# Expert layer: weights split by GpSimd during the attention stage, logits in the normalisation, 16-bit halves of rows and hidden layer, three tiles in flight

## The diff under test

- GpSimd splits both expert weights (up and down) into 16-bit halves, in place, during the narrow attention: one half-expert after every second head pair of batches 1 to 6, 24 in all, three operations each. The buffers have one spare expert in front so that the halves can be written where raw weights were already used.
- The router's logits are computed inside the layer normalisation's block.
- The normalised rows are split into halves before they are stored to DRAM; gathered rows are pairs of halves, turned by two 16-bit transposes and copied by one ScalarE operation.
- The hidden layer is split too (ScalarE hi, VectorE lo), and the down product is nine 16-bit products in place of three in float32.
- Tile j's down product follows tile j+2's up product, not tile j+1's.

```diff
 class Weights:
     def load(self, sp):
         for name, buf in self.buf.items():
-            sp.dma_start(buf[:], self.A[name]).then_inc(self.arrived, 16)
+            sp.dma_start(buf[:, 1:, :] if name in self.spare else buf[:], self.A[name]).then_inc(self.arrived, 16)
...
 def layernorm
+                if router:
+                    pe.wait_ge(router.weights.arrived, router.weights.all)
+                    for t in range(NT):
+                        if t % 4 == 0:
+                            pe.wait_ge(xnt_ready, NT // 4 * n + t // 4 + 1)
+                        ins = router.logits(pe, xnT, t)
+                    ins.then_inc(router.full, 1)
...
 def narrow_attention, gpsimd: batch(b, first, last), for p in range(NP)
                         if p % 2 == 0 and not (last and p >= NP - 4):
                             place_queries(NG * b + p // 2 + 2)
+                        if halves and 1 <= b <= 6 and p % 2 == 1:
+                            halves.one(pool, 4 * (b - 1) + p // 2)
...
+class Halves:
+    def __init__(self, nc, ctx, weights):
+        m = Stage(nc, ctx, "eh")
+        self.weights = weights
+        self.raw = [weights.buf["e_w1"], weights.buf["e_w2"]]
+        self.up, self.down = [w[:, :, :].bitcast(F16) for w in self.raw]
...
+    def one(self, pool, n):
+        e, pair = n // 2, (self.up, self.down)[n % 2]
+        w = self.raw[n % 2][:, e + 1, :]
+        size = 2 * HRT if n % 2 == 0 else RC * D
+        hi, lo = pair[:, e, 0:size], pair[:, e, size:2 * size]
+        if n == 0:
+            pool.wait_ge(self.weights.arrived, self.weights.all)
+        pool.tensor_scalar(w, w, SPLIT, None, ALU.mult).then_inc(self.scaled, 1)
+        pool.wait_ge(self.scaled, n + 1)
+        pool.tensor_copy(hi, w).then_inc(self.hi, 1)
+        pool.wait_ge(self.hi, n + 1)
+        pool.tensor_tensor(lo, w, hi, ALU.subtract).then_inc(self.split, 1)
+
+class Router:
...
+    def logits(self, pe, xnT, t):
+        return pe.matmul(self.bank[:, 1, t * NE:(t + 1) * NE], xnT[:, t * P:(t + 1) * P],
+                         self.weights.buf["e_wr"][:, :], start=True, stop=True)
...
 def experts, sync
-                sp.dma_start(tokens.rearrange("(t p) d -> p t d", p=P), xn[:, :, :]).then_inc(tokens_out, 16)
+                sp.wait_ge(rows_lo_ready, 1)
+                sp.dma_start(tokens.rearrange("(t p) d -> p t d", p=P),
+                             xr[:, :, :, :].rearrange("p t h d -> p t (h d)")).then_inc(tokens_out, 16)
...
 gpsimd
-                for e in range(NE):
-                    keep_lo(e)
...
 tensor: turn(j)
-                        pe.wait_ge(x_lo, j - 1)
-                    pe.transpose(pt[:, j % 2, 0:P], xs[:, j % XRING, :], ident[:, :]).then_inc(turned, 1)
+                        pe.wait_ge(rows_kept, j - 1)
+                    for h in range(2):
+                        ins = pe.transpose(pt[:, j % 2, h * P:(h + 1) * P], xs[:, j % XRING, h * D:(h + 1) * D],
+                                           ident_h[:, :])
+                    ins.then_inc(turned, 1)
...
 down(j)
-                    pe.wait_ge(up_kept, up_unit(j) + 1)
+                    pe.wait_ge(h_lo, j + 1)
...
                     for c in range(RC):
-                        ins = pe.matmul(py[:, y % 2, 0:D], hidden[:, j % 2, c, :], w2[:, bass.ds(e, 1), c, :],
-                                        start=(c == 0), stop=(c == RC - 1))
+                        acc, cols = py[:, y % 2, 0:D], slice(c * P, (c + 1) * P)
+                        hi = down_w[:, bass.ds(e, 1), c * D:(c + 1) * D]
+                        lo = down_w[:, bass.ds(e, 1), (RC + c) * D:(RC + c + 1) * D]
+                        pe.matmul(acc, hh[:, j % 2, cols], hi, start=(c == 0), stop=False)
+                        pe.matmul(acc, hl[:, j % 2, cols], hi, start=False, stop=False)
+                        ins = pe.matmul(acc, hh[:, j % 2, cols], lo, start=False, stop=(c == RC - 1))
...
                 pe.wait_ge(expert_ready, 1)
-                which = [pe.value_load(expert[0:1, j:j + 1], min_val=0, max_val=NE - 1) for j in range(2)]
-                pe.wait_ge(w_split, NE)
+                which = [pe.value_load(expert[0:1, 0:1], min_val=0, max_val=NE - 1)]
+                pe.wait_ge(halves.split, halves.all)
                 turn(0)
-                turn(1)
-                up(0)
-                pe.wait_ge(put_ready, 1)
-                for j in range(TILES):
-                    if j + 2 < TILES:
-                        which.append(pe.value_load(expert[0:1, j + 2:j + 3], min_val=0, max_val=NE - 1))
-                        turn(j + 2)
+                for j in range(TILES + 2):
                     if j + 1 < TILES:
-                        up(j + 1)
-                    if j + 1 in SHARED_AT:
+                        which.append(pe.value_load(expert[0:1, j + 1:j + 2], min_val=0, max_val=NE - 1))
+                        turn(j + 1)
+                    if j < TILES:
+                        up(j)
+                    if j in SHARED_AT:
                         for c in range(SC):
-                            up_shared(SHARED_AT.index(j + 1), c)
-                    down(j)
-                    if j in SHARED_AT:
-                        down_shared(SHARED_AT.index(j))
+                            up_shared(SHARED_AT.index(j), c)
+                    if j == 2:
+                        pe.wait_ge(put_ready, 1)
+                    if j >= 2:
+                        down(j - 2)
+                    if j - 1 in SHARED_AT:
+                        down_shared(SHARED_AT.index(j - 1))
...
 scalar
+                def keep_rows(j):
...
+                    act.activation(xst[:, j % 2, :, :].rearrange("d h q -> d (h q)"), pt[:, j % 2, 0:2 * P],
+                                   ACT.Copy).then_inc(rows_kept, 1)
+                def hidden_hi(j):
+                    act.wait_ge(up_kept, up_unit(j) + 1)
...
+                    act.activation(hh[:, j % 2, :], hidden[:, j % 2, :], ACT.Copy, scale=1.0 / SPLIT).then_inc(h_hi, 1)
...
                 act.wait_ge(weights.arrived, weights.all)
-                for e in range(NE):
-                    act.activation(wh[:, e, :], w1[:, e, :], ACT.Copy, scale=SPLIT).then_inc(w_hi, 1)
-                    act.wait_ge(w_hi, e + 1)
-                    act.activation(w1[:, e, :], w1[:, e, :], ACT.Copy, scale=SPLIT).then_inc(w_scaled, 1)
+                act.activation(xr[:, :, 0, :], xn[:, :, :], ACT.Copy, scale=SPLIT).then_inc(rows_hi_ready, 1)
...
 vector
                 dve.tensor_scalar(gate_u[:, :], gate, UNSPLIT, None, ALU.mult).then_inc(b_scaled, 1)
+                dve.wait_ge(rows_hi_ready, 1)
+                dve.scalar_tensor_tensor(xr[:, :, 1, :], xn[:, :, :], SPLIT, xr[:, :, 0, :], ALU.mult,
+                                         ALU.subtract).then_inc(rows_lo_ready, 1)
...
+                def hidden_lo(j):
+                    dve.wait_ge(h_hi, j + 1)
+                    dve.scalar_tensor_tensor(hl[:, j % 2, :], hidden[:, j % 2, :], 1.0 / SPLIT, hh[:, j % 2, :],
+                                             ALU.mult, ALU.subtract).then_inc(h_lo, 1)
...
-                dve.wait_ge(hi_ready, 2)
-                dve.scalar_tensor_tensor(xl[:, :], xnT[:, :], SPLIT, xh[:, :], ALU.mult,
-                                         ALU.subtract).then_inc(lo_ready, 1)
...
+                for j in range(TILES + 2):
+                    if j < TILES:
+                        hide(j)
...
+                    if 1 <= j <= TILES:
+                        hidden_lo(j - 1)
+                    if j >= 2:
+                        keep_y(j - 2)
...
                     if j == 0:
+                        dve.wait_ge(hi_ready, 2)
+                        dve.scalar_tensor_tensor(xl[:, :], xnT[:, :], SPLIT, xh[:, :], ALU.mult,
+                                                 ALU.subtract).then_inc(lo_ready, 1)
```

More of the change, by code:

```diff
@@ L82, with __init__ @@
 class Weights:
-    def __init__(self, nc, ctx, A, tag, shapes):
+    def __init__(self, nc, ctx, A, tag, shapes, spare=()):
         m = Stage(nc, ctx, tag)
+        self.spare = spare
         self.A = A
@@ L108, in __init__, with layernorm @@
         self.stat_ready = m.sem("stat_ready")
-def layernorm(nc, n, signals, x, xn, xnT, ident, *weights, folding=None):
+def layernorm(nc, n, signals, x, xn, xnT, ident, *weights, folding=None, router=None):
     with ExitStack() as ctx:
@@ L1224, in narrow_weights, with narrow_attention @@
         "n_lows": [P, 2], "n_fold": [P, 2 * VD]})
-def narrow_attention(nc, A, x, xnT, bias, gate, ident, weights, *later):
+def narrow_attention(nc, A, x, xnT, bias, gate, ident, weights, halves):
     MAXIMA = 2 * TB * NC
@@ L1381, in _ @@
                 sp.dma_start(ctxT[:, 1, :], A["ctxT"][1]).then_inc(ctxT_in, 16)
-                for w in later:
-                    w.load(sp)
+                if halves:
+                    halves.weights.load(sp)
                 for b in range(NB - 2):
```

(137 more changed lines are left out.)

5 lines of the change are left out of this document (removed).

## What the kernel has to compute

```python
def ffn(x, Ws1, bs1, Ws2, bs2, We1, be1, We2, be2, Wr, br):      # D=128, E=12 experts
    geglu = lambda h: (lambda a, g: a * gelu(g))(*split(h, 2))
    xf = x.reshape(-1, D)                                        # 2048 tokens
    ys = geglu(xf @ Ws1 + bs1) @ Ws2 + bs2                       # shared expert, width 256
    logits = (xf @ Wr + br) / 1.5
    top_val, top_idx = top_k(logits, 2)
    w = einsum('nke,nk->ne', one_hot(top_idx, E), softmax(top_val))
    act = geglu(einsum('nd,edh->enh', xf, We1) + be1)            # each expert: width 384
    yE = einsum('enh,ehd->end', act, We2) + be2
    return ys + einsum('end,ne->nd', yE, w)
```

## The kernel as it stood

| what | value |
|---|---|
| median time | 3163.83 us |
| the profiled execution's own time | 3160.83 us |
| its span | 3159.1 us |
| PE, PEld busy | 2847.9, 1526.9 us |
| DVE, ACT, POOL busy | 2373.1, 1875.2, 395.7 us |
| last attention output added to x | 2943.9 us |
| expert block begins | 2955.8 us |
| first tile's transpose | 2999.2 us |
| last scatter issued | 3140.4 us |

### Its profile

How to read it: one execution, slowest core, us unless ns; L and a number is a source line. 1 busy time by engine, 2 the same in 40 slices (tenths; PEclk the granted TensorE clock), 3 DMA queues, 4 the chain that set the end, 5 groups by cost and what they waited for, 6 DMA issues and landing times. The chain is left out here.

```text
span 3159.1 us, 58846 instructions
## 1 busy us (share of the span) xinstructions
PE 2847.9 (90%) x17020; PEld 1526.9 (48%) x17020; DVE 2373.1 (75%) x5021; ACT 1875.2 (59%) x3471; POOL 395.7 (13%) x456
## 2 busy tenths in 40 slices
PE   3799999999999999999988888599999999999496
PEld 2155454555545455555466666344433434443265
DVE  3788888888888888885555655488887887888554
ACT  1077676777768677779833433156665665666542
POOL 1200202010020201000011111110000000000364
PEclk7599999999999999999979988699999999999698
DMA  2100000000000000000000000020000000000012
GB/s 77 64 6 0 17 0 17 1 14 5 0 17 0 18 1 9 1 0 1 0 1 1 1 1 1 20 113 6 9 9 2 9 10 5 7 2 1 16 41 72
DMA packets 16882, 45.49 MB, mean 14 GB/s; under 512 B 3711, under 2 KB 10208, under 8 KB 15537
## 3 DMA queue, kind: packets, MB, share of 16 engines
q1 hardware_dynamic: 13874, 36.68, 3.4%
q0 software_dynamic: 2752, 5.64, 0.7%
HBM read 37.33 MB, written 4.92 MB: 13 GB/s over the span
## 5 line engine op out<-in xcount | busy, mean ns | idle before, releaser
L597 ACT ACTIVATE wa_prob<-wa_banks,wa_lift 128x512 f32<-128x512 f32 (+1 forms) x832 | 576.6, 693 | 287.4 <-DVE wa_prob_lo L671 194.1
L671 DVE TENSOR_TENSOR wa_prob_lo<-wa_prob,wa_prob_hi 128x512 f16<-128x512 f32 (+1 forms) x832 | 626.5, 755 | 99.0 <-ACT wa_prob_hi L597 98.0
L597 ACT ACTIVATE wa_prob_hi<-wa_banks,wa_lift 128x512 f16<-128x512 f32 (+1 forms) x832 | 577.2, 694 | 0.0
L1676 DVE TENSOR_REDUCE na_mx<-na_helper 128x1 f32<-128x401 f32 x1024 | 533.4, 568 | 50.4 <-PE na_helper L1462 36.1
L632 DVE TENSOR_REDUCE wa_mx<-wa_banks 128x401 f32 (+1 forms) x896 | 489.7, 570 | 77.1 <-PE wa_banks L450 75.2
L1612 ACT ACTIVATE na_prob<-na_scores 128x512 f32<-128x512 f32 (+1 forms) x832 | 443.5, 601 | 82.1 <-PE na_scores L1522 80.4
L1462 PE MATMUL na_helper<-na_k,na_q 128*128 128x401 f16 x1024 | 333.4, 343 | 6.2 <-DVE na_qc L1650 1.6
L468 PE MATMUL wa_banks<-wa_q_hi,wa_ctx_hi 97*128 (+3 forms) x832 | 320.5, 385 | 10.9 <-DMA wa_q_hi<-wa_shift 7.2
L478 PE MATMUL wa_pacc<-wa_prob_lo,wa_rows_hi 128*97 128x512 f16 (+1 forms) x832 | 317.9, 382 | 11.1 <-DVE wa_prob_lo L671 11.1
L531 PE MATMUL wa_pacc<-wa_prob_hi,wa_rows_hi 128*97 128x512 f16 (+1 forms) x832 | 320.5, 385 | 0.2
L469 PE MATMUL wa_banks<-wa_q_lo,wa_ctx_hi 96*128 (+3 forms) x832 | 319.0, 383 | 0.0
(11 more groups left out here) (285 smaller groups left out, 3967.2 us busy)
## 6 DMA issues: line engine op xcount, KB each, us to landing
wa_ctx_rows<-ctx_rows SPq DMA_DIRECT2D x8, 630.5 KB, 4.5
wa_ctxT<-ctxT SPq DMA_DIRECT2D x8, 606.6 KB
na_ctxT<-ctxT SPq DMA_DIRECT2D x8, 606.6 KB
ew_e_w<-e_w SPq DMA_DIRECT2D x1, 4608.0 KB, 20.8
ew_e_w<-e_w SPq DMA_DIRECT2D x1, 2304.0 KB, 27.4
ex_y_tokens<-ex_made SPq DMA_DIRECT2D x8, 256.0 KB, 5.1
all_x<-x SPq DMA_DIRECT2D x1, 1024.0 KB, 8.3
rw_r_wq<-r_wq SPq DMA_DIRECT2D x1, 1024.0 KB
```

Source lines behind the costliest of these rows:

```text
L597: ins = act.activation(out, scores[0:keys(t), score_slot(t, par), :], ACT.Exp, scale=UNSPLIT, bias=lift[0:keys(t), :])
L671: dve.tensor_tensor(prob_lo[ks, prob_slot(t), :], prob[ks, prob_slot(t, WRING), :], prob_hi[ks, prob_slot(t), :], ALU.subtract).then_inc(l ...
L1676: dve.tensor_reduce(mx[:, p % 2, k:k + 1], helper[:, bank, 0:w], AX_X, ALU.max).then_inc(freed, 1)
```

## Expected

VectorE's routing chain, then TensorE's loop of 43 tiles, were taken to set the expert stage's length. -9.6 - 2.2 + 3.8 - 9 - 1 + 1.2 = about -17 us gave 3147 us, between 3138 and 3157.

## Timing with the edit

Run time stayed within half a per cent, up by 0.38%.

3173.59 us against 3160.75 us (medians): ratio 1.0038, 95% interval 1.003 to 1.0046. The change makes the kernel slower by about 12.8 us. (3160.75 is the median of 20 runs of the kernel before; the 3163.83 further up was that of the first three.) The profiled execution took 3175.2 us, its span 3173.5.

A forecast was written before the change was run, and what follows sets the result against it.

The forecast's parts named there:

- the start of the stage: Expert stage before its loop: -9.6 us from VectorE's stretched operations, -2.2 from the first gather, +3.8 from logits and rows' halves.
- GpSimd's split is hidden in the attention stage: Attention stage: GpSimd's weight split, some 80 us in 24 slots, adds no time, as VectorE's reductions there read PSUM.
- the loop: Expert stage's 43 tiles: TensorE is the limit, and cheaper down products and transposes save 0.2 us a tile, 9 us in all.
- The step that failed: Loop's down product: nine 16-bit products take some 0.83 us against 0.93; with transposes, 0.2 us a tile saved.
- the tail: End of the expert stage: two more passes behind the last tile cost 1.2 us.
- The start of the loop: Beginning of the expert stage's loop of tiles: 1 us shorter.
- The forecast rival to slower: Split stretches VectorE for 80 us in attention, GpSimd paces the loop: some 3175 us; slower had chance 0.04.
- the 0.1 us a tile that two 16-bit transposes were to save: Transposes of gathered rows in the loop: two in 16 bits save 0.1 us a tile on TensorE.

## Afterwards

### Why the prediction was wrong

3147 us and a gain were forecast; the kernel took 3173.6 us against 3160.75, 12.8 us slower.

- **Right: the start of the stage, -8.0 us forecast, -8.2 measured.** The forecast was 9.6 us back from VectorE's operations that GpSimd's split had stretched, 3.8 us lost to the logits ahead of the barrier and to the rows' halves behind it, 2.2 us back from the first gather. Eight of the stretched operations now take 0.36 us (before 1.29 and 1.68), the ninth 0.26; the chain begins 3.3 us later behind the stage's start; the gather takes 1.20 us, before 3.22. The Trainium skill, page "SBUF — State Buffer", section "SBUF: two separate sides", has it that a VectorE operation with two SBUF inputs and a GpSimd operation that reads SBUF exclude each other on a shared port pair. The trace agrees: 1.68 us for 192 elements beside the split, 0.36 without it. That the sum came out within 0.2 us is in part luck: in two later runs with the same start the logits ran at a granted clock of 0.87 and 0.90 (partly at 2.4 GHz) instead of 0.50 (1.2 GHz), and the start took 3 us less.
- **Right: GpSimd's split is hidden in the attention stage.** It takes 86.1 us of GpSimd there (scaling 39.5, rounding 15.9, difference 30.7), and that stage, with its normalisation, took 940.4 us, before 940.7. VectorE's maxima, which read PSUM, kept 0.57 us each.
- **Wrong: the loop, -9 us forecast, +20.0 measured.** The step that failed priced nine 16-bit products from eighteen (1.66 us, so 0.83 for nine) against 0.93 us of the float32 product, and took the difference, with that of the transposes, as 0.2 us a tile off the limit. It took TensorE's busy time for the limit and put the rest of its instruction stream at nothing. The products were not mis-priced: their nine starts spread over 0.63 us. What limits is the stream: besides the products it carries a load of the next tile's expert number into a register, and register operations for the addresses of the weights. The float32 product kept the array busy for 0.93 us with three instructions of the program, and behind it the array stood idle for only 0.09 to 0.16 us; behind nine short products it stood idle for about 0.55 us. From the first down product to the next transpose a tile took 1.48 us instead of 1.01 (mean of 25 tiles between the shared blocks), 0.5 us on each tile.
- **The main cause, shown.** The loop, from the first to the last tile's transpose, took 133.4 us before and 153.4 with the change. With the load of the number taken out (one load for all tiles) it fell to 139.2 us, though every product, half and semaphore wait stayed. With fixed addresses in the down product alone it fell to 147.6, with no load and no address operation to 139.2, with the down product back in float32 to 141.7. The pieces do not add up, because behind them the waits for gathered rows and for the hidden layer's halves come up. (One number for all tiles changes which weights are read, not how many products there are.)
- **The rival that looked likely, the rows gathered too late.** With three tiles in flight a scatter comes later, and the gather of the tile six on stands behind it in GpSimd's queue. TensorE did wait for rows, but with nine buffers in place of six these waits went and a tile still took 3.3 to 3.5 us. It is the second limit: with the float32 product back, nine buffers instead of six took the loop from 141.7 to 135.3 us. The other rival, the longer chain to the hidden layer's halves, is small: TensorE waited for them for 0.2 us in 80 us of the loop. Nor is it the clock: at the full clock eight tiles and a shared block took 29.9 us, before 26.0.
- **Mis-sized: the tail.** Two more passes behind the last tile were priced at 1.2 us; from the last transpose to the last scatter it is 2.5 us more (1.3 more with the float32 product back). The start of the loop, forecast 1 us shorter, cannot be told from the slower tiles: its first ten took 3.2 us more. With the float32 product back and nine row buffers they took 1.1 us less than before.
- **The forecast rival to slower** had the split stretch VectorE in the attention stage, and GpSimd, held up by VectorE's split of the hidden layer, pace the loop. Neither happened: that stage kept its length, and GpSimd's indirect DMAs took 0.97 to 0.99 us in the loop, before 0.98. That its some 3175 us lie near the 3173.6 measured is chance.

What the rest of the change is worth is seen with the down product in float32 and nine row buffers: the stage is 6.0 us shorter than before the change, 8.2 us of it won in the start, while the loop is 1.9 us longer. So the 0.1 us a tile that two 16-bit transposes were to save did not show. The whole time, 3155.8 us against 3160.0 beside it, has an interval of the ratio from 0.9972 to 1.0014. What the transposes, and the order with three tiles in flight, are worth by themselves was not tried.

### What to carry to other kernels

Where weights are chosen by a register, count the engine's instructions, loads and register operations as a limit of its own, beside its busy time: a product that the profile shows as 0.22 us long may start each 0.056 us, or 0.12 us behind a register operation. A long instruction in such a loop is not only cost, it is time in which the stream can work ahead; before it is cut into short ones, see what hides behind it. Loading what the next round needs well ahead, or many numbers at once, is the way out that these runs suggest; it was not tried. Widening the distance between two steps also moves every ring that waits on the later one: check that its buffers still reach.

### What the runs showed of the hardware

- A register load on TensorE, in a stream with no slack, costs at least 0.4 us: with one load for all tiles, eight tiles and a shared block fell from 30.1 to 26.6 us, and other waits then took over. A register operation for an address costs at least 0.035 us (30.1 to 28.4 us with 48 fewer), and some 0.1 us on tiles where no wait took over (six fewer, 1.44 to 0.84 us from the first down product to the next transpose). Both nearly vanish where the array is held by something else: behind the float32 product the load left a gap of 0.09 to 0.16 us, and with one load the products with address operations started each 0.056 us.
- Pairs of weight load and 16-bit product of 128 x 128 by 128 run at 0.056 us each (eighteen starts over 0.95 us in the kernel with one load), with a weight load for every product. The Trainium skill, page "TensorE: Matmul & The Clock Gate", section "Back-to-back issue gap", gives about 81 ns for such pairs in a sustained stream. Most tiles of the loop before agree with that figure (eighteen starts over 1.34 to 1.39 us, 0.08 each), but the kernel with one load does not: in the loop before the other instructions set the pace, and the measurement decides.
- A VectorE operation with two SBUF operands of 2048 elements a partition (2.29 us) held up a GpSimd indirect DMA that began 0.14 us behind it: 3.22 us for the first gather beside it, 1.20 where none ran.
